# Graph network in one kernel: where layer 0 places its count batches and one-hots among the products, and what the first products of a layer wait for

**Trace summary.** The page is one execution under the profiler, slowest core; times in us unless marked ns, Lnnn a source line. Parts: engine busy times, 40 slices in busy tenths (PEclk is TensorE's granted clock), DMA queues, the critical chain, the costliest instruction groups (busy, mean ns, idle before and its releaser), DMA issues.

```text
span 2292.7 us, 33472 instructions
## 1 busy us (share of the span) xinstructions
PE 2121.4 (93%) x13610; PEld 1330.8 (58%) x13610; DVE 840.2 (37%) x1635; ACT 498.6 (22%) x638; POOL 1324.4 (58%) x1285
## 2 busy tenths in 40 slices
PE   5589989899999999999999999999989999899993
PEld 2456656665666666666666665665655655455552
DVE  5867767643233422233222332333442101112241
ACT  4454545520112211112111121221231001000000
POOL 2077774006777167772577734777403777557773
PEclk8799999999999999999999999999999999999996
DMA  4335435255564655645455564665545665667752
GB/s 129 112 104 165 148 123 151 78 173 185 184 194 137 174 166 187 190 148 169 158 191 186 156 185 148 193 193 178 124 160 167 217 220 166 201 206 253 239 186 66
DMA packets 208269, 384.69 MB, mean 168 GB/s; under 512 B 33055, under 2 KB 146077, under 8 KB 207982
## 3 DMA queue, kind: packets, MB, share of 16 engines
q1 hardware_dynamic: 103606, 250.13, 33.1%
q0 software_dynamic: 41040, 84.20, 14.0%
q10 hardware_dynamic: 63464, 48.15, 6.7%
HBM read 314.93 MB, written 67.44 MB: 167 GB/s over the span
## 4 chain that ended last, share of the span: by engine, by line
PE 80%; DVE 7%; POOL 4%; DMA 4%; issue 3%; ACT 1%; ACTq 0%; POOLq 0%; DVEq 0%
PE banks L1417 50%; PE banks L1435 7%; POOL scratch L534 4%; PE banks L1516 4%; PE banks L1517 4%; PE banks L1518 4%; PE banks L1509 3%; PE banks L1510 3%; DMA scratch<-m_rows,idxT 3%; PE banks L1549 2%; PE banks L1384 2%; DVE arena L941 1%; PE banks L1592 1%; PE banks L1599 1%; PE banks L1609 1%
## 5 line engine op out<-in xcount | busy, mean ns | idle before, releaser
L534 POOL DMA_INDIRECT scratch<-m_rows,idxT x1260 | 1307.0, 1037 | 898.5 <-issue 468.4
L1417 PE MATMUL banks<-ring,arena 128*128 128x448 fp8e3 (+1 forms) x3234 | 640.2, 356 | 9.0 <-DVE arena L1132 9.0
L1417 PE MATMUL banks<-ring,parts 128*128 128x448 fp8e3 (+1 forms) x3234 | 639.4, 356 | 2.4 <-ACT arena L728 2.1
L1417 PEld LDWEIGHTS banks<-ring,arena 128*128 128x128 f16 x3234 | 312.6, 98 | 303.8 <-issue 12.7
L1417 PEld LDWEIGHTS banks<-ring,parts 128*128 128x128 f16 x3234 | 312.5, 98 | 295.7 <-issue 14.0
L1435 PE MATMUL banks<-ring,parts 128*128 128x448 fp8e3 (+1 forms) x1078 | 222.8, 357 | 2.1 <-DVE parts L993 2.1
L1509 PE MATMUL banks<-scratch 128*128 128x128 fp8e3 x1260 | 170.6, 221 | 39.8 <-DMA scratch<-m_rows,idxT 38.4
L588 ACT ACTIVATE ring<-banks 128x1000 int16<-128x1000 f32 x132 | 160.6, 1296 | 117.2 <-PE banks L1384 113.1
L1510 PE MATMUL banks<-scratch 128*128 128x128 fp8e3 x1260 | 170.7, 221 | 0.0
L1509 PEld LDWEIGHTS banks<-scratch 128*128 128x128 f16 x1260 | 123.7, 99 | 63.1 <-DMA scratch<-m_rows,idxT 43.1
L630 ACT ACTIVATE arena<-banks,c_gate 128x448 f32<-128x448 f32 x70 | 44.4, 634 | 531.3 <-PE banks L1518 531.3
(11 more groups left out here) (227 smaller groups left out, 1922.1 us busy)
## 6 DMA issues: line engine op xcount, KB each, us to landing
ring<-pair_counts SPq DMA_DIRECT2D x120, 896.0 KB, 4.7
ring<-pair_counts SPq DMA_DIRECT2D x90, 672.0 KB, 4.4
pair_counts<-ring SPq DMA_DIRECT2D x10, 2800.0 KB, 11.0
scratch<-m_rows,idxT POOLq DMA_INDIRECT x1260
scratch<-edge_hot SPq DMA_DIRECT2D x60, 288.0 KB
m_rows<-parts ACTq DMA_DIRECT2D x28, 448.0 KB
ring<-pair_counts SPq DMA_DIRECT2D x24, 512.0 KB, 4.1
m_rows<-arena ACTq DMA_DIRECT2D x21, 448.0 KB
```

Of the source, the lines that this page charges most:

```text
L534: pool.indirect_dma_start(edge_rows[:, n % SLOTS, :], None, rows_d[layer % 2], bass.IndirectOffsetOnAxis(ap=idxT[:, i:i + 1], axis=0), bou ...
L1417: return pe.matmul(psA[:, b, 0:width], m_rows[layer % 2][:, t, part, :], pair[:, b * H:b * H + width, r], start=t == part == 0, stop=t == ...
```

**Old kernel.**

| what | value |
| --- | --- |
| time, median of 3 | 2290.5 us |
| profiled execution: its time, its span | 2295.83 us, 2292.7 us |
| PE busy | 2121.4 us (93%) |
| DVE busy, ACT busy, POOL busy | 840.2, 498.6, 1324.4 us |
| PE share of the chain that ended last | 80% |
| first product of layer 0 starts, end of layer 0 | near 95 us, near 495 us |

**Task.**

```python
def step(h, w):                                   # five times, layers 0 to 4
    m = h @ w                                     # rows: 6250 x 128
    agg = segment_sum(m[src], dst, num_segments=n_nodes)
    gi = agg @ gru_wih.T + gru_bih
    gh = h @ gru_whh.T + gru_bhh
    r, z = sigmoid(ir + hr), sigmoid(iz + hz)
    n = tanh(i_n + r * h_n)
    return (1.0 - z) * n + z * h
x = layernorm(x + sigmoid(relu(relu(h) @ dec_w1.T + b1) @ dec_w2.T + b2))
# twice, layers 5 and 6: relu((h + segment_sum(h[src], dst) / degree) @ W + b)
x = layernorm(x + z)
```

**Modification.** Four things. In layer 0 the batches of a chunk are issued between the chunk's products, evenly by tiles, and no longer after them. The first two edge one-hots and the low part of the first strip's `h` move on VectorE from before layer 0's loop to its chunks 2, 4 and 3, and the high part of the first strip's `h` moves on ScalarE from behind the row stores to before the first batches. `gather_plan` assumes for layer 0 a start at 20 us (8 before) and 1.47 us between gathers (1.335 before). In the first strip of a later layer each chunk waits for the strips of rows that it reads; before, chunk 0 waited for six of seven strips and the last chunk for all.

```diff
-    clock, begun, issued, used, plan = 0.0, 8.0 if layer == 0 else None, [], [], {}
+    pace = GATHER_US if layer else FIRST_GATHER_US
+    clock, begun, issued, used, plan = 0.0, 20.0 if layer == 0 else None, [], [], {}
...
+            act.activation(h_hi, hT[:, 0:W], ACT.Copy).then_inc(s["h_hi_set"], 1)
+
             def m0_high(t):
...
                 rows_store(t + 1, t, 0)
-            act.activation(h_hi, hT[:, 0:W], ACT.Copy).then_inc(s["h_hi_set"], 1)
...
             clear_rows()
-            edge_onehot(0)
-            edge_onehot(1)
...
-            h_low(0)
...
+                    if u == 0 and c in (2, 4):
+                        edge_onehot(c // 2 - 1)
+                    if u == 0 and c == 3:
+                        h_low(0)
...
-                for t in range(2 * CUTS[c], min(2 * CUTS[c + 1], TILES)):
+                tiles = range(2 * CUTS[c], min(2 * CUTS[c + 1], TILES))
+                todo = list(batches_in(u, c, PE_SHARE))
+                share = len(todo)
+                for t in tiles:
                     q, r = divmod(t, 2)
+                    while todo and (t - tiles[0]) * share >= (share - len(todo) + 1) * len(tiles):
+                        batch(todo.pop(0))
...
+                for n in todo:
+                    batch(n)
...
-                if n == 0 and c in (0, STRIPS - 1):
-                    pe.wait_ge(s["lo_set"], layer * STRIPS - (c == 0))
+                if n == 0:
+                    rows_of = range(2 * CUTS[c] // TPS, (min(2 * CUTS[c + 1], TILES) - 1) // TPS + 1)
+                    pe.wait_ge(s["lo_set"], max(q_of(layer - 1, strip) for strip in rows_of) + 1)
...
                             first_dense(n, c)
-                            for k in batches_in(n, c, PE_SHARE):
-                                batch(k)
```

More of the change, by code:

```diff
@@ L151, in gather_plan @@
                 i = len(used)
-                when = max(begun, issued[-1] + GATHER_US if issued else 0.0, used[i + 1 - SLOTS] if i >= SLOTS else 0.0) + GATHER_US
+                when = max(begun, issued[-1] + pace if issued else 0.0, used[i + 1 - SLOTS] if i >= SLOTS else 0.0) + pace
                 if when + LANDING_US > clock and (n, c) != (units(layer) - 1, STRIPS - 1):
                     break
-                issued += [when - GATHER_US, when]
+                issued += [when - pace, when]
                 chunks += [i, i + 1]
@@ L164 @@
 STAGE_US = {"gates0": 3.7, "gates1": 3.7, "rows": 1.8, "dec1": 1.6, "dec2": 1.8, "x1T": 1.8, "hid": 3.2, "y": 3.6, "mean": 1.8}
-DENSE_US, GATHER_US, LANDING_US, EDGE_US, BATCH_US = 0.765, 1.335, 10.0, 0.115, 0.55
+DENSE_US, GATHER_US, LANDING_US, EDGE_US, BATCH_US, FIRST_GATHER_US = 0.765, 1.335, 10.0, 0.115, 0.55, 1.47
 GATHERS = [gather_plan(layer) for layer in range(7)]
```

**Forecast.** The prediction took TensorE's order to bound the kernel where the change acts, so idle time removed there shows almost in full. Its terms summed as 6 - 1.5 + 17 + 2 + 1.6 = 25 us, so 2265 us, range 2253 to 2279.

**After the run.** The edit saved 1.5% of the run time.

The changed kernel takes 2256.82 us (median of 4 runs, 2254.98 to 2260.65) against 2292.19 us before (4 runs, the three of the table and one more). The ratio is 0.9849, 95% interval 0.9829 to 0.9870: 35.4 us less. The profiled execution took 2256.55 us, its span is 2254.9 us.

The account below looks back on a forecast made before the run.

Parts of the forecast that it names:

- The spread of the batches: Layer 0's batches: with products between, VectorE has time for the third batch's one-hots; 60% of 28.2 us waits saved, 17 us.
- The way to a slower kernel that the prediction feared: Layer 0: some 100 spread batches come too early, each stalling products 0.1 us more; 10 us, 2296 us; slower: chance 0.04.
- The gather plan: Layer 0: the 6.7 us of waits for gathered rows partly go, but TensorE reaches them earlier; 2 us saved.
- The entry into layer 0: Chunk 2's products start near 107.4 instead of 113.61, 6 us saved; moved one-hots cost VectorE lead later, 1.5 us lost.
- The waits for rows in later layers: They bind once, at layer 5's start, where products also need the drained sums; 1.6 us saved, not the whole pause.

**Why the prediction held, and where its terms were off.**

The main cause of the measured outcome: layer 0's batches of edge counts, spread among the products, give VectorE and ScalarE the products' time to refill and empty the two buffers, and the new gather plan lets TensorE keep what that saves. With the batches put back in a row the changed kernel took 19.3 us more (2276.13 against 2256.82); with the old plan put back it took 26.5 us more (2283.35).

The prediction was 2265 us with a range of 2253 to 2279; the measured 2256.82 us lies inside, and the gain is 35.4 us where 25 were expected. That it lies inside is in part luck. The sum took each part by itself; by itself, on the kernel before, the spread gave 10.0 us where 17 were taken and the plan 9.9 where 2 were. These two errors nearly cancel, and some 10 us more came only from the two together, which the sum does not hold. Term by term:

- **The spread of the batches, 17 us predicted, 19.3 measured inside the change, 10.0 alone.** The prediction took 60% of the waits for VectorE's one-hots. These waits, after the entry, fell from 28.2 to 12.0 us, 57%. The reason given was half of it. The prediction, and the profile, named only VectorE, whose one-hots for the third batch take 1.49 us from the moment the first is counted. ScalarE's eviction of the first batch starts in that same moment and takes some 1.3 us. With the batches put back in a row, the kernel took 2276.13 us. With VectorE's last product of each batch left out of that, it took 8.2 us less (5.3, when each is measured against the kernel before that ran beside it), and each third batch looked at still waited 1.0 us. With the evictions cut to a quarter it took 1.3 us less, with both 20.3 us. The spread helps because it gives both engines the time. The way to a slower kernel that the prediction feared, some 100 batches that each stall the products by 0.1 us more, did not come: 10 waits are left after the entry, where 23 were. In the changed kernel a batch starts at 166.35, products follow at 166.83, ScalarE evicts from 167.03 to 168.41, and the next batch but one starts at 169.22 without a wait.
- **The gather plan, 2 us predicted: the step that failed.** The prediction said that the 6.7 us of waits "partly go, but TensorE now reaches them earlier". That gave 2 us. The plan alone gave 9.9 us, and putting the old one back cost the changed kernel 26.5. The second half of the sentence was the larger effect, and it should have been priced. GpSimd issues its 180 gathers at nearly the same pace, from 114.9 to 376.4 us in the kernel before and from 113.5 to 376.2 in the changed one. The old plan puts 134 of them ahead of the gates of the seventh half strip (the new one 108), and the 134th is issued at 311.05. So TensorE reaches these gates at 316 to 318 us whatever it saved earlier: 317.7 before, 315.6 with the batches spread alone, 318.2 with only the old plan put back, and 286.7 in the changed kernel. Spread alone gave 10.0 us, plan alone 9.9 us, but the two together with the new waits for rows 32.9 us. By the spans that is 10.5, 10.4 and 31.4. The prediction added terms that raise each other's worth.
- **The entry into layer 0, 6 us less 1.5 predicted, 2.9 measured and not clear of noise.** The mechanism was as predicted: two batches at once, the third held by ScalarE's row stores, the products behind it near 107.4 (107.24 measured). The size was priced on the kernel before, where the batches stand in a row. Once the batches are spread, the old places of the one-hots and of the first h parts cost less: with them put back the kernel took 2259.73 us, 2.9 us more by the medians and 1.0 by the spans of the two profiled executions. The pause grew from 4.8 to 9.4 us, while the waits of the batches after 112 us fell from 12.0 to 9.8, which fits the lead that VectorE otherwise loses to the one-hots. The pause itself varies: in the trace with only the old gather plan put back it is 2.8 us, with the same work at the entry. With the batches in a row the entry was worth more. There the plan alone took 10.4 us off the span (on another chip), and plan, entry and waits for rows together 15.0, which leaves some 4.6 us for the last two. No run takes the entry alone.
- **The waits for rows in later layers, 1.6 us predicted, 0.8 to 0.9 seen in the traces.** They bind once, at layer 5, and the drained sums take over at once: the wait of the first products fell from 9.0 to 8.1 us. The step stopped one operation short: VectorE's last subtraction of the drain (0.57 us) stood behind the one that was read. The time outside the span, from the first to the last instruction, also fell, from some 3.2 to 1.6 us, in every kernel with the new waits and in none without. The prediction had no term for it. No run took this part of the change away by itself, so its worth stays open.
- **The clock was left out of the sum.** The prediction named slow products behind the pause, but gave the clock no term. Waits explain 29.0 of the 37.0 us in layer 0. The other 8.0 fit the granted clock: 0.83 from 90 to 130 us and 0.97 from 130 to 330 before, 0.96 and 0.99 after. Read as a mix of the levels 1.2 and 2.4 GHz, with figures that are rounded, that is (0.13 x 40 + 0.02 x 200) = 9.2 us less of lost full-speed time, part of it in pauses. This is an estimate; it was not tested by itself.

Two batches among the products of the changed kernel, in its timeline:

```profile
166.35 0.63 PE L1387 MATMUL banks<-arena 128*128 128x125 f16 x8
...
166.83 1.30 PE L1443 MATMUL banks<-ring,parts 128*128 128x448 fp8e3 x6
167.03 1.38 ACT L589 ACTIVATE ring<-banks 128x1000 int16<-128x1000 f32 x1 [1.37 <-PE banks L1387]
...
169.22 0.65 PE L1387 MATMUL banks<-arena 128*128 128x125 f16 x8
```

**What to carry to other kernels.**

When two engines serve a two-deep buffer in turn with TensorE, one filling what it reads and one emptying what it writes, read when each of them ends, not only the one that the profile names: a tie of 1.49 and some 1.3 us hid ScalarE behind VectorE, and shortening either alone gave 8.2 and 1.3 us where both gave 20.3. Before savings on one engine are added up, look for a stream that it must not outrun (here 180 gathers that took 260 to 269 us in the seven kernels with all their work), and move what consumes it to where the faster engine will be. Such parts can be worth much less alone than together: 10.5 and 10.4 us of the span alone, 31.4 together.

**What the runs showed of the hardware.**

The longer pauses of TensorE cost more than themselves here. With the old gather plan put back, the waits for gathered rows were 17.9 us, up to 4.4 at a time, and all waits in layer 0 rose by 19.4 us, but the kernel took 26.5 us more. From 130 to 330 us the granted clock was 0.94, and 0.99 in the changed kernel. After one pause of 4.8 us eight products took 3.13 us where the next eight took 1.68, near the ratio of the two levels of 1.2 and 2.4 GHz. This bears out the Trainium skill, "TensorE: Matmul & The Clock Gate", section "Part 1: The HAM clock gate": in its words "the default state is throttled, and activity releases the throttle".

The short waits did not do so over the middle of layer 0. With the batches put back in a row they waited 28.7 us in 22 waits, none over 3.0, yet the granted clock from 130 to 330 us was 1.00, and the kernel took 19.3 us more for 16.4 us more of waits:

```profile
130.00:330.00 200.00, 183.34 (x1511) 125.78 (x1509) 149.16 (x284) 105.47 (x105) 157.64 (x140) 1.00 0.48 150
```

A releaser that the profile names as an engine's queue can be a stand-in. With VectorE's product left out, 19.5 us of waits were put down to VectorE's queue, whose work was done 0.58 us before TensorE started (203.28 against 203.86), while ScalarE's eviction ended within about 0.2 us of that start.
